# Cross attention: weighted values made for two steps at a time

**Profile.** The page is one execution under the profiler, slowest core; times in us unless marked ns, Lnnn a source line. Parts: engine busy times, 40 slices in busy tenths (PEclk is TensorE's granted clock), DMA queues, the critical chain, the costliest instruction groups (busy, mean ns, idle before and its releaser), DMA issues.

```text
span 142.6 us, 3213 instructions
## 1 busy us (share of the span) xinstructions
PE 126.4 (89%) x1143; PEld 76.6 (54%) x1143; DVE 112.9 (79%) x283; ACT 81.3 (57%) x179; POOL 43.8 (31%) x84
## 2 busy tenths in 40 slices
PE   4999888698878998996998999999979999699991
PEld 1356666343223334342453455556768899389991
DVE  6458797879999898996999598564859986997783
ACT  3035713841138897885887689784564763366530
POOL 8351002017230202112021225342444665264540
PEclk9999999999999999999999999999999999999999
DMA  4999607855671034200000000000000000010001
GB/s 124 350 332 367 165 5 106 166 95 80 127 141 36 0 55 67 39 11 1 5 0 12 0 5 0 5 0 0 5 0 0 5 0 0 0 37 5 2 0 37
DMA packets 8255, 8.49 MB, mean 60 GB/s; under 512 B 808, under 2 KB 6320, under 8 KB 8240
## 3 DMA queue, kind: packets, MB, share of 16 engines
q1 hardware_dynamic: 7952, 7.47, 22.7%
q10 hardware_dynamic: 288, 0.82, 1.6%
HBM read 4.75 MB, written 0.26 MB: 35 GB/s over the span
## 4 chain that ended last, share of the span: by engine, by line
PE 57%; DVE 14%; DMA 13%; ACT 7%; issue 5%; POOL 2%; SPq 0%; DVEq 0%; ACTq 0%; POOLq 0%
PE ps L1110 10%; PE ps L1113 9%; PE ps L1095 9%; DMA qst<-nmp 8%; PE ps L1134 8%; PE ps L1052 5%; PE ps L1068 4%; ACT pT L496 3%; DMA xs<-x 3%; DVE xbo L807 2%; DMA qst<-qparts 2%; DVE m L815 2%; PE ps L911 2%; PE ps L933 1%; DVE big L636 1%
## 5 line engine op out<-in xcount | busy, mean ns | idle before, releaser
L815 DVE TENSOR_REDUCE m<-ps 128x2 f32<-128x1024 f32 x32 | 38.0, 1219 | 3.1 <-PE ps L1052 2.9
L496 ACT ACTIVATE pT<-ps 128x512 f32<-128x512 f32 x64 | 34.5, 590 | 9.1 <-PE ps L1068 8.7
L534 ACT ACTIVATE big<-ps,bup 128x256 f32<-128x256 f32 x32 | 15.1, 470 | 13.3 <-PE ps L1113 12.8
L1052 PE MATMUL ps<-kst,qst 64*128 64x512 bf16 x64 | 18.1, 382 | 3.7 <-DMA qst<-nmp 3.1
L1095 PE MATMUL ps<-pT,vaug 128*32 128x256 f32 x256 | 20.4, 391 | 0.0
L1110 PE MATMUL ps<-xnT,wexp 128*128 128x256 f32 x64 | 20.1, 396 | 0.3 <-DVE big L766 0.3
L1068 PE MATMUL ps<-qst,kst 64*128 64x256 bf16 x128 | 18.9, 273 | 0.4 <-ACT pT L496 0.2
L1113 PE MATMUL ps<-xnT,wexp 128*128 128x256 f32 x64 | 19.0, 379 | 0.0
L336 POOL TENSOR_TENSOR big<-big 128x256 f32<-128x256 f32 x19 | 13.9, 732 | 16.1 <-DVE big L769 6.4
L766 DVE TENSOR_SCALAR big<-ps,w 128x256 f32<-128x256 f32 x32 | 15.3, 479 | 3.0 <-PE ps L1110 2.8
L769 DVE TENSOR_SCALAR big<-big 128x256 f32<-128x256 f32 x32 | 11.0, 345 | 8.1 <-ACT big L534 7.9
(11 more groups left out here) (138 smaller groups left out, 163.8 us busy)
## 6 DMA issues: line engine op xcount, KB each, us to landing
wexp<-gu SPq DMA_DIRECT2D x1, 2048.0 KB, 11.4
kst<-kparts SPq DMA_DIRECT2D x16, 128.0 KB, 3.2
qst<-qparts SPq DMA_DIRECT2D x16, 64.0 KB, 2.4
ctx_sb<-ctxT ACTq DMA_DIRECT2D x1, 512.0 KB, 4.8
w<-pack SPq DMA_DIRECT2D x1, 412.0 KB, 5.6
w<-pack ACTq DMA_DIRECT2D x1, 290.0 KB, 3.5
xs<-x SPq DMA_DIRECT2D x2, 128.0 KB, 4.2
out<-xbo SPq DMA_DIRECT2D x2, 128.0 KB, 1.9
```

The lines of the kernel that those rows point to most:

```text
L496: nc.scalar.activation(pT2[:, g % RING, 1 - k:4:2, :], psb(4 + k).rearrange("p (j q) -> p j q", j=2), ACT.Exp, scale=float(HD2) ** -0.5).t ...
L534: nc.scalar.activation(u1[:, n % 2, :], ps[:, 2 + n % 2, 0:S], ACT.Identity, bias=bias_u).then_inc(u1_ready, 1)
L815: nc.vector.tensor_reduce(m2[:, qt, 2 * pair:2 * pair + 2], ps[:, s2_bank(g):s2_bank(g) + 2, :], AX.X, ALU.max, negate=True).then_inc(m2_r ...
L1052: last = mm(psb(s2_bank(g) + s), qst[half, pair, b, qt * P:(qt + 1) * P], kst[half, pair, b * SK:(b + 1) * SK], start=True, stop=True)
```

**Starting point.**

- median of three runs: 144.63 us
- profiled execution: 144.38 us, span 142.6 us
- TensorE matmuls busy: 126.4 us, 89%
- VectorE busy: 112.9 us, 79%
- ScalarE busy: 81.3 us, 57%
- GpSimd busy: 43.8 us, 31%
- TensorE clock granted: 9 tenths or more in all 40 slices
- chain that ended last: PE 57%, DVE 14%, DMA 13%, ACT 7%, issue 5%

**Task.**

```python
# x: (2, 256, 128), ctx: (2, 512, 128)
x = x + windowed_attention(layernorm(x))       # 8 heads, window 32, a sink
# cross attention, 16 heads of 8 columns
q, k, v = layernorm(x) @ Wq.T, ctx @ Wk.T, ctx @ Wv.T     # split into heads
p = softmax(q @ k.T / sqrt(8))                 # 256 x 512 for each head
x = x + (p @ v) @ Wo.T                         # heads side by side
x = x + experts(layernorm(x))                  # 8 experts of 256, best 2 of each row
```

**Modification.** A step whose index (counted from the first step with weighted values) is even makes no weighted values; the odd step after it makes those of both, one block after the other. All other instructions and all semaphores stay.

```diff
                 if LAG2 + LAGV <= g < STEPS + LAG2 + LAGV:
-                    weighted_values(g - LAG2 - LAGV)
+                    if (g - LAG2 - LAGV) % 2:
+                        weighted_values(g - LAG2 - LAGV - 1)
+                        weighted_values(g - LAG2 - LAGV)
```

**Forecast.** No single engine was taken to set the pace: from 44 to 79 us the chain was TensorE work broken by the maxima's transfer. Terms -0.6 + 1.5 - 1.3, about -0.4 us, gave 144.2 us, range 142.3 to 146.3.

**Effect.** The edit cost 0.79% of the run time.

The changed kernel takes 144.84 us (median of 20 runs, 144.56 to 146.59), the kernel before, run beside it, 143.93 us (median of 20, 143.09 to 145.5). The ratio is 1.0079, 95% interval 1.0058 to 1.01: 0.9 us slower.

A forecast was written before the change was run, and what follows sets the result against it.

The forecast's parts named there:

- From step 32 on the joining saves about 0.12 us a pair, 0.6 us in all: TensorE from about 80 us: a second values block behind the first costs 0.45 us, not 0.57; five pairs save 0.6 us.
- The transfer of the maxima starts 0.2 to 0.3 us sooner in each quad and is no longer waited for: 1.3 us: Before step 32: ScalarE copies outputs and maxima once values end, so the transfer starts earlier, saving about 1.3 us where waited for.
- Pairing costs 0.25 us in one pair of each quad, 1.5 us in all: Before step 32: the second step's scores need banks the first's exponentials empty; 0.25 us lost per quad, 1.5 us for six.
- a plain pair: Before step 32: scores, two exponentials, last key scores and 1.0 us of values, about 2.6 us against 2.35 us unpaired.
- The sum: Whole kernel: -0.6 us from step 32 on, +1.5 us from pairing, -1.3 us from the transfer, about -0.4 us.

**Why the prediction was wrong.**

I forecast 144.2 us, 0.4 us faster, and the kernel became 0.9 us slower (144.84 beside 143.93 us), inside the range but on the other side. That the time lies so near the forecast is partly luck: I counted from 144.63 us, the median of three runs, which is 0.7 us above that of the twenty. **The main cause: with the values of two steps in one block, the scores of two steps stand one behind the other before step 32, and the second can't be finished until ScalarE, and partly VectorE, have emptied the few banks that the first filled; then TensorE works a whole microsecond on values while they run dry.** With pairs made only before step 32 the kernel took 145.35 us beside 144.04 us. With the transfers of the maxima left out of both orders, so that their wait hides nothing, four steps (a quad) took 6.07 us paired and 5.43 us unpaired; with the exponentials also cut to half their queries the lead of the unpaired kernel fell from 2.5 to 1.2 us. ScalarE's part is shown by that; VectorE's part is read from the chain of waits alone.

- *From step 32 on the joining saves about 0.12 us a pair, 0.6 us in all.* Right. A joined block takes 1.00 us where two took 0.57 us each, and with pairs made only from step 32 on the kernel took 143.23 us beside 144.04 us, 0.8 us less (0.1 to 1.3). The page "TensorEngine Tiling (Array Packing)" of the Trainium skill, section Key Properties, says that a change of tiling mode drains the TensorE. The trace agrees in direction: scores run as 64\*128, values as 128\*32, and one switch to values and one back less save 0.14 us.
- *The transfer of the maxima starts 0.2 to 0.3 us sooner in each quad and is no longer waited for: 1.3 us.* The size came out near, by luck; the reason was a small part of it. With the transfers of all quads but the first left out, the kernel before fell from 144.04 to 142.2 us, the changed one only from 144.84 to 144.67 us, so the change had already removed 1.84 - 0.17 = 1.7 us of that wait (1.6 us if each is taken against the kernel before that ran beside it). But between 44 and 80 us the kernel before had the transfer on its chain in three quads, not in all, and a start 0.2 to 0.3 us sooner would be worth at most 0.9 us there. In those three the transfer landed 2.8, 3.3 and 3.2 us after its issue, in the other three after 1.8 us; in the changed kernel all six landed after 1.7 to 2.1 us. From an issue to the first key scores that need it the changed kernel has 2.3 us (57.80 to 60.11 us), so a landing of 3.3 us would still have been waited for. Why the transfers landed sooner no run tested.
- *Pairing costs 0.25 us in one pair of each quad, 1.5 us in all.* This is the step that failed; the mechanism was right and the size was about half. Without the transfers the paired order took 144.67 us against 142.2 us, 2.5 us more, and that already contains the gain of about 0.8 us from step 32 on, so about 3.3 us are lost before it. A quad took 6.07 us against 5.43 us, 0.64 us more, not 0.25 us. In the first quad with values, where the kernel before had no transfer to wait for, it was 7.13 us against 6.27 us.
- *Why twice as much.* I gave a plain pair 2.6 us; it took 3.00 us: 0.43 us until the first exponential starts, 1.14 us until the second one has released the last key scores, 0.39 us of those, and 1.04 us of values. I had left only about 0.15 us for the last key scores. And I took the pair that holds the copies of outputs and maxima to be free. It took 3.07 us, as ScalarE makes those copies after the values end and only then the exponentials that the second step waits for; the turn of the outputs on TensorE, too, started only once the copy of the maxima had emptied the bank that both use. What that bank costs by itself no run tested. VectorE, which I left out, came on top: with half exponentials and no transfers the paired quads still took 5.27 us against 4.90 us, and their chain passed through its reductions.
- *The sum.* By the runs it is -0.8 (from step 32) + 3.3 (pairing before it) - 1.7 (transfer wait) = +0.8 us; 0.9 us was measured. It had to close, since the 3.3 us are the rest of a difference. The two traces without transfers confirm the split roughly: from the maxima's turn near 44 us to the second expert chunk they took 35.87 us unpaired and 39.09 us paired, 3.2 us more, and from there to the end 60.42 and 60.05 us, 0.4 us less. The forecast was a small difference of terms larger than itself, and one of them was off by a factor of two.

**What to carry to other kernels.**

Two short blocks of work are a filler for the engines that feed on the work around them; joined, they saved a switch on the engine that runs them (0.14 us a pair) and starved the others. Whether buffers that hold as many steps as are joined would prevent that, no run here tested. Join where the neighbouring work is long and feeds no one in a hurry (here beside the expert chunks, -0.8 us), not where each result is consumed at once (+1.3 us). When an order removes a wait that the trace shows, ask what that wait was hiding: here, in the quads that had such a wait, the removed wait and the new ones for ScalarE and VectorE took nearly the same time (18.3 us before, 18.2 us after, for three quads), and the quad that had none lost 0.9 us.

**What the runs showed of the hardware that I had not expected.**

The transfer of the maxima, 16 KB each time, took two quite different times in the kernel before: from 44 to 79 us it landed after 1.8, 2.8, 1.8, 3.3, 1.8 and 3.2 us. In the three long cases a packet of the instruction queue q8 was moved just ahead of its data. The transfers of before from 62 to 68 us (each GB/s figure is one of 40 slices, 0.15 us):

```profile
GB/s 0 0 0 0 0 0 0 0 0 0 109 0 0 58 45 0 0 0 0 7 0 0 0 0 0 0 0 0 0 0 0 0 0 0 0 0 0 0 0 0
...
q8 instruction: 1, 0.02, 1.4%
...
qst<-nmp SPq DMA_DIRECT2D x1, 16.0 KB, 3.3
```

And from 68 to 72 us (slices of 0.1 us), where no such packet was moved:

```profile
GB/s 0 0 0 0 0 0 0 0 0 0 0 0 0 0 0 0 0 0 0 0 0 0 0 0 0 0 41 98 26 0 0 0 0 0 0 0 0 0 0 0
...
q1 hardware_dynamic: 48, 0.02, 1.7%
...
qst<-nmp SPq DMA_DIRECT2D x1, 16.0 KB, 1.8
```

In the first the instruction packet comes first, the transfer's data about 0.5 us behind it, and a last piece another 0.75 us later; it landed after 3.3 us instead of 1.8 us. The late piece accounts for about half of that; no data moves after 65 us in this view, though the transfer landed at 66.08 us, and what filled the rest isn't seen. In the kernel after, between 63 and 67 us, such a packet came behind the transfer, which landed in 1.7 us. The other traces fit: with pairs only from step 32 on, where this part has the order of before, the same three transfers landed after 3.1, 3.2 and 3.4 us; with pairs only before it all six after 1.7 or 1.8 us. That the packet delays the transfer is read from this coincidence; no run tested it. If it does, the size of the wait that the change removed depends on when instructions are fetched.
